# Windowed attention: batch 1's preparation in pieces between batch 0's jobs, and two overwritten matmuls ahead of each job's scores

### Which function is being tuned?

```python
def _L1_attn_ref(x, Wq, bq, Wk, bk, Wv, bv, Wo, bo):      # 16 heads of 16, 2 kv groups, windows of 32
    q = (xp @ Wq + bq).reshape(B, Lp, H, D).transpose(0, 2, 1, 3)
    k = (xp @ Wk + bk).reshape(B, Lp, G, D).transpose(0, 2, 1, 3)
    v = (xp @ Wv + bv).reshape(B, Lp, G, D).transpose(0, 2, 1, 3)
    starts = jnp.arange(num_windows) * (W // 2)           # windows overlap by half
    ...
    scores = jnp.einsum('brgnqd,bgnkd->brgnqk', qg, kw) * scale
    attn = jax.nn.softmax(scores, axis=-1)
    og = jnp.einsum('brgnqk,bgnkd->brgnqd', attn, vw)
    ...
    o = o[:, :L, :]
    return o @ Wo + bo

x = x + _layernorm(_L0_attn_ref(_layernorm(x), ...))
x = x + _layernorm(_L0_ffn_ref(_layernorm(x), ...))       # experts
x = x + _layernorm(_L1_attn_ref(_layernorm(x), ...))      # windowed attention
x = x + _layernorm(_L1_ffn_ref(_layernorm(x), ...))
```

### What was edited?

The order of every engine's list is changed, the jobs are ordered by tokens first and query group second, both batches' projections get banks of their own, and the products with the values and the output projections each keep one bank instead of two. The norm's inverse root moves from a ScalarE square root and a VectorE reciprocal to a power on GpSimd. Clearing the key and value tiles moves from GpSimd to VectorE, moving the keys from GpSimd's queue to SyncE's, filling the value tile from VectorE to ScalarE. Ahead of each job's scores TensorE runs two 512-column matmuls into the bank that the scores then overwrite.

```diff
-    def act_root(self, act, k):
-        act.wait_ge(self.spread_ready[k], 1)
-        act.activation(self.root[k][:], self.spread[k][:], ACT.Sqrt).then_inc(self.root_ready[k], 1)
...
+    def pool_scale(self, pool, chain, k):
+        pool.wait_ge(self.known[k], self.n)
+        chain.step(pool.tensor_scalar(self.minus[k][:], self.mean_var[k][:, :, 0], -1.0, None, ALU.mult))
+        chain.link(pool.tensor_scalar(self.spread[k][:], self.mean_var[k][:, :, 1], LN_EPS, None, ALU.add))
+        chain.link(pool.tensor_tensor(self.scale[k][:], self.spread[k][:], self.power[:, 0:self.n], ALU.pow))
+        pool.tensor_tensor(self.shift[k][:], self.minus[k][:], self.scale[k][:], ALU.mult).then_inc(self.affine_ready[k], 1)
...
-        JOBS = [(b, rr, mq) for b in range(BATCH) for rr in range(RR) for mq in range(4)]
+        JOBS = [(b, rr, mq) for b in range(BATCH) for mq in range(4) for rr in range(RR)]
+        NJ, NB = len(JOBS), len(JOBS) // BATCH
+        kv_bank, q_bank, v_bank, tail_bank = (bank[0:2], turned), (bank[2:4], turned), (bank[5], bank[7]), (bank[2], bank[5])
...
@@ VectorE, in the loop over i
+                    if i < 3:
+                        weigh(c0, i)
+                    if i == 2:
+                        c0.dve_known(dve, chain, "y")
+                        b.dve_low(dve, turned)
+                        b.dve_low_tail(dve, tail_bank[1])
+                    if 3 <= i < 6:
+                        weigh(c1, i - 3)
...
+                    if i == NB - 1:
+                        arrange(RR)
@@ ScalarE
+                take_kv(0)
+                for rr in range(RR):
+                    take_q(0, rr)
+                duplicate(0)
                 act.wait_ge(a.turned, KT + 1)
                 b.act_apply(act, "x")
...
+                values(0)
+                arrange(1)
                 for i in range(NJ + 4):
+                    if i == 2:
+                        b.act_high(act, turned)
+                        b.act_high_tail(act, tail_bank[1])
+                    if i == 4:
+                        take_kv(1)
+                    if i in (5, 6):
+                        take_q(1, i - 5)
+                    if i == 5:
+                        duplicate(1)
+                    if i == 7:
+                        values(1)
...
+                    if i == NB - 1:
+                        arrange(RR + 1)
+                    if i == NB + 5:
                         before.act_apply(act, 0)
-                turn.act_apply(act, 0)
+                    if i == NJ:
+                        turn.act_apply(act, 0)
@@ TensorE
-                used[0].pe_turn(pe, turned)
-                used[0].pe_turn_tail(pe, turned)
-                projections(0)
-                pe.wait_ge(used[0].low, KT + 1)
                 turn_v(0)
-                used[1].pe_turn(pe, turned)
-                used[1].pe_turn_tail(pe, turned)
-                projections(1)
                 for i in range(NJ + 7):
...
+                        for f in range(KT):
+                            pe.matmul(bank[i % 2][:], wq_hi[:, f, 0:P], keep.xT_hi[:, f, 0:SEG], start=f == 0, stop=f == KT - 1)
                         for j in range(4):
...
+                    if i == 1:
+                        pe.wait_ge(used[0].low, KT + 1)
+                        used[1].pe_turn(pe, turned)
+                        pe.wait_ge(v_sb, 1)
+                        used[1].pe_turn_tail(pe, tail_bank[1])
+                    if i == 3:
+                        project_kv(1)
+                    if i in (4, 5):
+                        project_q(1, i - 4)
+                    if i == 6:
+                        turn_v(1)
```

More of the change, by code:

```diff
@@ L1671, with __init__ @@
 class GroupNorm:
[L1676 to L1677 removed]
+    def __init__(self, c, tag, keep, y, tiles, z, turned, power):
+        self.keep, self.y, self.tiles, self.n, self.power = keep, y, tiles, len(tiles), power
         sb = lambda n, shape: c.sb(f"{tag}_{n}", shape)
@@ L1680, in __init__ @@
         self.stats, self.mean_var = ({k: sb(f"{n}_{k}", [P, self.n, w]) for k in kinds} for n, w in (("stats", 6), ("mean_var", 2)))
[L1681 to L1684, removed]
+        self.minus, self.spread, self.scale, self.shift = ({k: sb(f"{n}_{k}", [P, self.n]) for k in kinds} for n in ("minus", "spread", "scale", "shift"))
+        self.known, self.affine_ready, self.z_ready = ({k: c.sem(f"{tag}_{n}_{k}") for k in kinds} for n in ("known", "affine", "z"))
+        self.added, self.turned, self.high, self.low, self.applied = (c.sem(f"{tag}_{n}") for n in ("added", "turned", "high", "low", "applied"))
         self.z = z
@@ L1694, in dve_stats, with dve_known, dve_apply @@
         chain.step(dve.bn_stats(self.stats[k][:, i, :], self.source(k)[:, self.tiles[i], :]))
-    def dve_spread(self, dve, chain, k):
+    def dve_known(self, dve, chain, k):
         chain.wait()
         for i in range(self.n):
-            chain.step(dve.bn_aggr(self.mean_var[k][:, i, :], self.stats[k][:, i, :]))
-        chain.wait()
-        dve.tensor_scalar(self.spread[k][:], self.mean_var[k][:, :, 1], LN_EPS, None, ALU.add).then_inc(self.spread_ready[k], 1)
-    def act_root(self, act, k):
-        act.wait_ge(self.spread_ready[k], 1)
-        act.activation(self.root[k][:], self.spread[k][:], ACT.Sqrt).then_inc(self.root_ready[k], 1)
[L1707 to L1710, removed]
+            dve.bn_aggr(self.mean_var[k][:, i, :], self.stats[k][:, i, :]).then_inc(self.known[k], 1)
+    def pool_scale(self, pool, chain, k):
[4 more added lines that the diff above has]
+        pool.tensor_tensor(self.shift[k][:], self.minus[k][:], self.scale[k][:], ALU.mult).then_inc(self.affine_ready[k], 1)
+    def dve_apply(self, dve, k):
+        dve.wait_ge(self.affine_ready[k], 1)
+        for i, t in enumerate(self.tiles):
+            last = dve.tensor_scalar(self.part(k, i), self.source(k)[:, t, :], self.mean_var[k][:, i, 0:1], self.scale[k][:, i:i + 1],
+                                     ALU.subtract, ALU.mult)
+            if i + 1 < self.n:
+                last.then_inc(self.applied, 1)
+        last.then_inc(self.z_ready[k], 1)
+        dve.wait_ge(self.applied, self.n - 1)
     def act_apply(self, act, k):
@@ L1734, in dve_x @@
             self.dve_stats(dve, chain, "x", i)
-        self.dve_spread(dve, chain, "x")
+        self.dve_known(dve, chain, "x")
     def columns(self):
@@ L1746, in pe_turn, with pe_turn_tail @@
             last.then_inc(self.turned, 1)
-    def pe_turn_tail(self, pe, banks):
-        pe.wait_ge(self.low, KT)
+    def pe_turn_tail(self, pe, bank):
         for k in range(KT):
-            last = pe.transpose(banks[0][:, k * TAIL_ROWS:(k + 1) * TAIL_ROWS], self.part("x", TPS)[0:TAIL_ROWS, k * P:(k + 1) * P],
+            last = pe.transpose(bank[:, k * TAIL_ROWS:(k + 1) * TAIL_ROWS], self.part("x", TPS)[0:TAIL_ROWS, k * P:(k + 1) * P],
                                 self.keep.ident[0:TAIL_ROWS, 0:TAIL_ROWS])
@@ L1773, in dve_low, with dve_low_tail @@
             dve.tensor_tensor(self.keep.xT_lo[:, k, at], banks[k][:], self.keep.xT_hi[:, k, at].bitcast(F32), ALU.subtract).then_inc(self.low, 1)
-    def dve_low_tail(self, dve, banks):
+    def dve_low_tail(self, dve, bank):
         at = self.columns()[1]
         dve.wait_ge(self.high, KT + 1)
-        dve.tensor_tensor(self.keep.xT_lo[:, :, at], self.tail(banks), self.keep.xT_hi[:, :, at].bitcast(F32), ALU.subtract).then_inc(self.low, 1)
+        dve.tensor_tensor(self.keep.xT_lo[:, :, at], self.tail(bank), self.keep.xT_hi[:, :, at].bitcast(F32), ALU.subtract).then_inc(self.low, 1)
 def combine_and_norm(nc, keep, sorted_y, y, window, w):
@@ L1805, in window_attention @@
         turned = bank[6:8]
-        RING = 8
+        RING, AHEAD = 8, 3
         got = keep.acc[:].rearrange("p s k t -> p (s k t)").rearrange("p (b r f) -> p b r f", b=2, r=RING)
         z = {"y": [spare, before.z[:, 0:1, :]], "x": [turn.z, before.z[:, 1:2, :]]}
-        used = [GroupNorm(c, f"used{b}", keep, y, list(range(b * PER_BATCH, b * PER_BATCH + USED_TILES)), z, True) for b in range(BATCH)]
-        rest = [GroupNorm(c, f"rest{b}", keep, y, list(range(b * PER_BATCH + USED_TILES, (b + 1) * PER_BATCH)), z, False) for b in range(BATCH)]
+        power, powered = sb("power", [P, USED_TILES]), c.sem("powered")
+        used = [GroupNorm(c, f"used{b}", keep, y, list(range(b * PER_BATCH, b * PER_BATCH + USED_TILES)), z, True, power) for b in range(BATCH)]
+        rest = [GroupNorm(c, f"rest{b}", keep, y, list(range(b * PER_BATCH + USED_TILES, (b + 1) * PER_BATCH)), z, False, power) for b in range(BATCH)]
         ORDER = [t for group in used + rest for t in group.tiles]
@@ L1829, in window_attention @@
         most, inv = ([sb(f"{n}{x}", [P, SEG // WIN]) for x in range(2)] for n in ("most", "inv"))
-        o = [spare[:, x, :] for x in range(2)]
+        o = [sb(f"o{x}", [P, 4 * 2 * GD])[:] for x in range(2)]
```

(182 more changed lines are left out.)

67 lines of the change are left out of this document (25 added, 42 removed).

### What does the profiler show before the change?

How to read it: one execution, slowest core, us unless ns; L and a number is a source line. 1 busy time by engine, 2 the same in 40 slices (tenths; PEclk the granted TensorE clock), 3 DMA queues, 4 the chain that set the end, 5 groups by cost and what they waited for, 6 DMA issues and landing times. The chain is left out here.

```text
span 1264.6 us, 19609 instructions
## 1 busy us (share of the span) xinstructions
PE 1161.6 (92%) x6948; PEld 1014.3 (80%) x6948; DVE 762.5 (60%) x1588; ACT 511.8 (40%) x957; POOL 241.5 (19%) x271
## 2 busy tenths in 40 slices
PE   5999999999999999999999968599997489889996
PEld 5988899998988889998989856477766379768886
DVE  4756757566575656575665778444438654576644
ACT  5674443444343443434345552122213552353322
POOL 1111101011010101011110100233328222222211
PEclk9999999999999999999999978699988566889998
DMA  4001001000000000010000061333433240000001
GB/s 142 9 1 34 10 1 42 0 33 8 0 33 8 0 33 8 0 41 0 0 1 1 1 219 66 112 107 107 106 96 89 69 140 1 1 1 1 18 17 34
DMA packets 29289, 50.32 MB, mean 40 GB/s; under 512 B 5200, under 2 KB 19504, under 8 KB 27952
## 3 DMA queue, kind: packets, MB, share of 16 engines
q1 hardware_dynamic: 25136, 38.81, 9.2%
q0 software_dynamic: 4096, 10.75, 3.3%
HBM read 36.70 MB, written 10.49 MB: 37 GB/s over the span
## 5 line engine op out<-in xcount | busy, mean ns | idle before, releaser
L619 POOL TENSOR_TENSOR linear_out_squares<-linear_out_squares,lin_sq 128x512 f32<-128x512 f32 x64 | 91.2, 1426 | 599.8 <-ACT lin_sq L520 596.8
L41 PE MATMUL lin_bank<-keep_xT_hi,lin_w_hi 128*128 128x512 f32 x384 | 155.3, 404 | 2.6 <-DVE keep_xT_lo L230 2.6
L42 PE MATMUL lin_bank<-keep_xT_lo,lin_w_hi 128*128 128x512 f32 x384 | 152.4, 397 | 0.0
L43 PE MATMUL lin_bank<-keep_xT_hi,lin_w_lo 128*128 128x512 f32 x384 | 152.2, 396 | 0.0
L575 DVE TENSOR_TENSOR lin_st<-lin_bank,lin_mask 128x512 f32<-128x512 f32 x64 | 44.3, 692 | 175.7 <-PE lin_bank L430 175.7
L516 ACT ACTIVATE lin_o<-lin_bank 128x512 f32<-128x512 f32 x64 | 38.3, 599 | 191.4 <-PE lin_bank L461 191.4
L457 PE MATMUL lin_bank<-lin_st,lin_v 128*128 128x128 f32 x512 | 94.0, 275 | 0.0
L41 PEld LDWEIGHTS lin_bank<-keep_xT_hi,lin_w_hi 128*128 128x128 f32 x384 | 72.8, 190 | 17.9 <-issue 3.0
L461 PE MATMUL lin_bank<-lin_qd,lin_state 128*128 128x128 f32 x448 | 87.2, 276 | 0.0
L43 PEld LDWEIGHTS lin_bank<-keep_xT_hi,lin_w_lo 128*128 128x128 f32 x384 | 72.4, 189 | 17.7
L42 PEld LDWEIGHTS lin_bank<-keep_xT_lo,lin_w_hi 128*128 128x128 f32 x384 | 72.7, 189 | 14.7
(11 more groups left out here) (367 smaller groups left out, 2825.5 us busy)
## 6 DMA issues: line engine op xcount, KB each, us to landing
lin_raw<-in_wp SPq DMA_DIRECT2D x8, 1024.0 KB, 4.8
sorted_y<-linear_out_acc SPq DMA_DIRECT2D x48, 128.0 KB, 2.1
experts_up_expert_up<-in_wgu SPq DMA_DIRECT2D x16, 352.0 KB, 6.9
experts_down<-in_wdn SPq DMA_DIRECT2D x16, 176.0 KB
keep_x<-in_x SPq DMA_DIRECT2D x4, 512.0 KB, 7.5
lin_raw_out<-in_wop SPq DMA_DIRECT2D x8, 256.0 KB, 2.7
tokens_x<-linear_out_acc SPq DMA_DIRECT2D x4, 512.0 KB, 10.2
tail_q<-tail_qT SPq DMA_DIRECT2D x32, 64.0 KB, 2.0
```

The costliest lines, as they stand in the source:

```text
L41: nc.tensor.matmul(out, lh, rh, start=first, stop=False, skip_group_check=skip)
L42: nc.tensor.matmul(out, lh, rl, start=False, stop=False, skip_group_check=skip)
L43: return nc.tensor.matmul(out, ll, rh, start=False, stop=last, skip_group_check=skip)
L619: pool.tensor_tensor(part, part, sq[:, a, :], ALU.add).then_inc(squares_sb, 1)
```

### How long did it take before?

| | us |
|---|---|
| median of three runs | 1276.07 |
| lowest, highest | 1272.76, 1276.13 |
| the profiled execution's own time | 1266.34 |
| its span in the profile | 1264.6 |
| TensorE busy in the span | 1161.6 (92%) |
| VectorE, ScalarE, GpSimd busy | 762.5, 511.8, 241.5 |
| mean granted clock of TensorE, share of full speed | 0.935 |

### What was expected?

TensorE and its clock were taken as the bound: jobs 40, output projections 16, batch 1's pieces 9, added products 8 make 73 us; with 8 us of stalls the stage ends 22 us earlier, giving 1253 us, range 1239 to 1268.

### Did it help?

Faster: a run takes 1.6% less time than it did.

The changed kernel takes 1252.64 us at the median of four runs (1250.02 to 1259.54), the one before 1275.04 us (1272.76 to 1276.13): a ratio of 0.9838, with a 95% interval of 0.9801 to 0.9875, or 22.4 us less. The profiled executions differ by less: spans of 1264.6 and 1257.4 us, 7.2 us apart. The profiled execution of before, 1266.34 us, is faster than any of its timed ones, and that of after, 1259.54 us, is the slowest of its four.

A forecast was written before the change was run, and what follows sets the result against it.

The forecast's parts named there:

- The first job starts near 1004, 17 us earlier: Attention: with batch 1's chain out of the wait, the first job's score product starts near 1004 instead of 1021.27.
- Batch 0's norm starts some 6 us earlier because a ScalarE root is gone: Ahead of the first job: batch 0's norm loses a ScalarE root and starts some 6 us earlier.
- The added products cost about 8 us and hold the clock; then sixteen jobs cost 40 us: Job loop: 32 added 512-column products cost about 8 us; if they hold TensorE's clock, 16 jobs cost 40 us.
- The output projections are spread: Job loop: interleaving query groups spreads the output projections, of which four stood in a row at the end, 8.46 us.
- The stage ends near 1085: Attention stage: 73 us of TensorE work plus 8 us of stalls end it near 1085, 22 us earlier.
- The 8 us set aside for stalls: Attention stage: 8 us for stalls where ScalarE or VectorE waits for batch 1's moved queries.
- The 9 us for batch 1's pieces: Attention stage: batch 1's pieces take about 9 us of TensorE's 73 us.
- The feed-forward part shifts as a whole: Behind the attention stage: the feed-forward part shifts as a whole.
- The rival, the products don't raise the clock and the kernel takes 1293 us: Attention: 16 jobs at 4.66 + 0.96 us, 90 us; stage ends near 1124, kernel about 1293 us; chance of slower 0.07.

### Why the number was right and not every step of the reasoning

The prediction was 1253 us, the measured time 1252.64, 22.4 less than before. The main cause of the gain is the shorter stretch ahead of the first job; the new job order keeps the loop of jobs from giving it back. Three lengths in two profiles of each kernel show this (us):

| | before | before, second | changed | changed, second |
|---|---|---|---|---|
| end of the experts to batch 0's first projection | 51.5 | 58.0 | 47.9 | 47.0 |
| from there to the first job | 28.4 | 29.4 | 13.4 | 14.6 |
| loop: first job to the last output projection's end | 85.6 | 85.5 | 95.5 | 90.5 |

Batch 1's preparation no longer stands ahead of the first job: that is the second row, some 15 us in either pair. The first row adds 3.7 us in the first pair and 11.0 in the second. The loop, which now holds batch 1's preparation, takes back 9.9 and 5.0. With only the job order put back in the changed kernel the loop grew to 109.0 us and the kernel took 1271.26 us; with only the job order changed in the old kernel it took 1270.96, both against 1274.11 on that chip. The added products are no part of the gain: with them left out the kernel took 1247.8 us, 26.8 less than before, with them 1253.01 on the same chip.

- *The first job starts near 1004, 17 us earlier.* Right for the execution it was read from: 1004.18 against 1021.27. In the second pair of profiles it is 1003.53 against 1025.41, 21.9 us.
- *Batch 0's norm starts some 6 us earlier because a ScalarE root is gone.* The size was not met and the reason is not shown. Batch 0's projections start 2.0 us earlier in the first pair and 7.2 in the second (3.7 and 11.0 counted from the end of the experts). A wait of VectorE of 4.72 us in the second execution of before, and of 12.2 us in two kernels that keep its preparation (the old one with the added products, and with the new job order), is in no profile of the new preparation. The root, the clears and GpSimd's gathers, which now wait for the arrival of the third tile before them, all changed here, and none was tried by itself.
- *The added products cost about 8 us and hold the clock; then sixteen jobs cost 40 us.* This is the step that failed. The cost was about right: 0.40 us a job at the full clock and 0.94 us at the lower one (5.60 against 4.66), which for four jobs at the lower and twelve at the full clock makes 8.6 us. But in no profiled execution did the products bring the clock up. In the changed kernel the first four jobs run at 0.50 with them, and with the job order put back three jobs do so again, TensorE 100% busy. The clock rises where batch 1's projections or output projections run, and stays at 1.00 where an output projection comes with every second job: for 31.51 us in the changed kernel, and in the old kernel with the job order alone changed for 27.29 us with no product added. With the job order put back it fell once more although an output projection followed every job, each held up for 1.21 us. Taking the products out shortened the loop from 90.5 to 85.4 us, so they returned some 3.5 of their 8.6 us at most, where in one of two profiles a dip to 0.58 was missing.
- *The output projections are spread.* The prediction named it as a relief of the 8.46 us at the end. Its larger effect is on the clock in the middle of the loop: the loop without the added products takes 85.4 us with batch 1's preparation in it, as long as the old one (85.6) without.
- *The stage ends near 1085.* It ended at 1099.71 in the first profile and 1094.05 in the second, as the loop took 95.5 and 90.5 us in place of 81. The 8 us set aside for stalls were about right: TensorE was idle for 8.6 and 8.0 us in the loop, of which 5.82 and 4.77 are the second job's wait for ScalarE to arrange the second group's queries. The 9 us for batch 1's pieces, for which the prediction gives no row, came out at 9.2 and 8.5. What was missing is the lower clock, above all in the first four jobs: TensorE was busy for 87.0 and 82.5 us in place of 73.
- *The feed-forward part shifts as a whole.* Right: from the last output projection to the end it takes 157.7 to 157.8 us in all four profiles.
- *The rival, the products don't raise the clock and the kernel takes 1293 us.* Its premise came true in the profiled executions and its price did not, since it put the projections and all sixteen jobs at the lower clock; only the first four, and sometimes a few later, were. Its sum is also short of what it names: behind 90 us of jobs it leaves 30, which eight output projections take alone at the lower clock (3.72 us each), so batch 1's pieces are not in it.

That the number came out so close is luck. The loop was put 9.5 to 14.5 us too short. Against that, the 22 us were read from an execution of before whose stretch from the experts' end to the first job took 80.0 us; it took 87.3 in the second profile, and 88.3 and 90.0 in two kernels that keep that preparation. That execution was faster than its kernel's timed runs, and the forecast took the 22 us off the median all the same (1276.07 less 22 is 1254; the forecast says 1253). The two misses nearly cancel.

The Trainium skill, "TensorE: Matmul & The Clock Gate", section "What's actually happening", puts it as "the default state is throttled, and activity releases the throttle", with two levels, 1.2 and 2.4 GHz. The trace agrees on the two levels: long stretches read 0.50 or 1.00, and a job without its output projection takes 4.66 or 2.5 us. The trace adds that a TensorE without any idle time can stay at the lower level: 47.67 us at 100% busy and 0.50 in the old kernel with the products added.

Left open: why the old kernel with the products added took 1263.51 us in one run of four and about 1287 in three. The mean granted clock was 0.950 in that run and 0.927 to 0.934 in the others, so there the products may have held the clock; it has no profile. Open too is whether the products save the dip between batch 1's projections and the first output projection or whether chance does, and what VectorE waits for ahead of the first job in most executions of the old preparation. Keeping the old job order with two banks for the output projection, or arranging the second query group ahead of batch 1's norm, was not tried. No execution of before at its median of 1274 to 1275 us was profiled: the second pair is 16.8 us apart, so some 5 us of the gain are in no pair of profiles.

### What carries over to other kernels?

Look for real full-size products that can be moved between small ones before adding idle work: here the projections and output projections that had to run anyway carried the clock, and products added for nothing cost 5.2 us. Two reorderings can each be worth 3 us and, together, 22, so an interleaving is judged whole. One profile of each kernel is one draw: check the profiled execution's own time against the timed ones before a difference of profiles is taken for the gain, or a forecast read from it.

### What did the runs show of the hardware?

A VectorE cast of 128x512 took 4.14 us in the first profile of before and 0.43 us in the other places looked at. Timeline of VectorE, then of GpSimd:

```profile
967.27 4.14 DVE L950 CAST tail_h_h_hi<-tail_h 128x512 fp32r<-128x512 f32 x1
```
```profile
967.45 1.83 POOL L1878 MEMSET tail_k<- 128x2048 f32 x1
969.20 1.93 POOL L1879 MEMSET tail_v<- 128x2176 f32 x1
```

It ends at 971.41, 0.28 us behind GpSimd's two large clears (971.13). In two kernels that keep these clears on GpSimd, a cast of 96x512 that falls into the second clear takes 0.51 and 0.57 us in place of 0.42, and it too ends 0.29 and 0.28 us behind that clear.

The Trainium skill, "SBUF — State Buffer", section "SBUF: two separate sides", says that GpSimd's operations and those of VectorE in a two-port mode share one pair of ports, that it is an exclusive lock for the whole instruction, and that the one that does not get it blocks. The rows agree that the two overlap and that the cast is held up until the clears end; the clears take as long in the second profile of before (1.83 and 1.95 us), where no cast falls into them. By the page the one that starts first gets the ports; here GpSimd's first clear starts 0.18 us after the cast, by spans that are rough on GpSimd, so who held the ports first is not shown, nor that the cast ran in a two-port mode. The change moves the clears to VectorE ahead of its first step, where they end at 948.11, and the six casts of that tile then take 0.423 to 0.429 us.
